# Moving the routing-weight multiplication of a decoder layer's expert stage from VectorE to GpSimd

### What does this kernel compute?

```python
topv, topi = jax.lax.top_k(probs, K)
topv = topv / jnp.sum(topv, axis=-1, keepdims=True)
cw = jnp.zeros((T, E), t.dtype).at[jnp.arange(T)[:, None], topi].add(topv)
g = jnp.einsum('td,eid->eti', t, eg_w)
u = jnp.einsum('td,eid->eti', t, eu_w)
hh = jax.nn.silu(g) * u
routed = jnp.einsum('eti,edi,te->td', hh, ed_w, cw)
shared = jax.nn.silu(t @ sg_w.T) * (t @ su_w.T) @ sd_w.T
out = x + (routed + shared).reshape(b, s, d)
```

### What does the change do?

GpSimd makes `hid`; VectorE keeps `gated` and `hh_lo` in each step. GpSimd's other work in the stage, `wm_lo` and the additions of the outer residual, is put between its multiplications, in the order of the steps.

```diff
-            for g in range(G):
-                outer_residual(g)
-            with pool.Fori(1, BODIES) as i:
-                for j in range(JB):
-                    expert_weights_low(i, j)
+            outer_residual(0)
+            def weigh(i, s, first):
+
+                n, par = MSTEPS * i + s, s % 2
+                pool.wait_ge(gated_ready, n + 1)
+                if not first or s >= 2:
+                    pool.wait_ge(hh_lo, n - 1)
+                pool.wait_ge(ld_weight[slot_of(s, first)], 32 * slot_loads(i, s, first))
+                nc.gpsimd.tensor_tensor(hid[:, par, :], weight[slot_of(s, first)][:], gated[:, par, :], ALU.mult).then_inc(hid_ready, 1)
+
+            for s in range(MSTEPS):
+                if s % JB == 0 and s // JB + 1 < G:
+                    outer_residual(s // JB + 1)
+                if not shared(s, True):
+                    weigh(0, s, True)
+                if s > MSTEPS - JB:
+                    expert_weights_low(1, s % JB - 1)
+            with pool.Fori(1, BODIES - 1) as i:
+                for s in range(MSTEPS):
+                    weigh(i, s, False)
+                    if s == 0:
+                        expert_weights_low(i, JB - 1)
+                    if s > MSTEPS - JB:
+                        expert_weights_low(i + 1, s % JB - 1)
+            for s in range(MSTEPS):
+                weigh(BODIES - 1, s, False)
+                if s == 0:
+                    expert_weights_low(BODIES - 1, JB - 1)
...
         @block.vector
...
-                if not shared(s, first):
-                    dve.wait_ge(gated_ready, n + 1)
-                    dve.wait_ge(ld_weight[slot_of(s, first)], 32 * slot_loads(i, s, first))
-                    nc.vector.tensor_tensor(hid[:, par, :], weight[slot_of(s, first)][:], gated[:, par, :], ALU.mult).then_inc(hid_ready, 1)
```

### What did one profiled run look like?

One profiled execution on the slowest core, in us unless ns is written; L12 is line 12 of the kernel. 1 busy time (PEld: TensorE's weight loads), 2 busy tenths in 40 slices (PEclk: granted clock), 3 DMA queues, 4 the chain that ended last, 5 costly groups with the idle time before them and its releaser, 6 DMA issues.

```text
span 1021.4 us, 16952 instructions
## 1 busy us (share of the span) xinstructions
PE 985.5 (96%) x6232; PEld 873.9 (86%) x6232; DVE 606.2 (59%) x1729; ACT 410.9 (40%) x1060; POOL 165.3 (16%) x136
## 2 busy tenths in 40 slices
PE   5969999999999999999999999999999999999996
PEld 3658999999999999999999888888888888888875
DVE  5665655556565565665656666565555555555566
ACT  2377533343342424434345555432242243233233
POOL 0002212122121221212113220120030020011000
PEclk9979999999999999999999999999999999999998
DMA  8000000000000000000000020141132124124112
GB/s 303 22 11 16 16 22 21 11 21 11 20 21 10 21 21 10 21 10 10 1 2 1 23 99 23 43 140 63 63 117 83 62 62 143 63 64 142 62 42 94
DMA packets 25036, 50.78 MB, mean 50 GB/s; under 512 B 4193, under 2 KB 6626, under 8 KB 24226
## 3 DMA queue, kind: packets, MB, share of 16 engines
q1 hardware_dynamic: 24994, 50.24, 15.1%
HBM read 47.99 MB, written 2.23 MB: 49 GB/s over the span
## 4 chain that ended last, share of the span: by engine, by line
PE 90%; DVE 6%; ACT 2%; issue 1%; DMA 0%; SPq 0%; POOL 0%; DVEq 0%; ACTq 0%
PE bank L320 72%; PE bank L388 6%; PE bank L469 5%; PE bank L395 3%; PE bank L333 2%; DVE stats L901 1%; PE bank L335 1%; DVE hid L1135 1%; DVE hh_lo L1139 1%; DVE gated L1125 1%; ACT hh_hi L765 1%; DMA w_row<-in_aw 0%; DVE hT_lo L958 0%; DVE xs L944 0%; PE bank L352 0%
## 5 line engine op out<-in xcount | busy, mean ns | idle before, releaser
L662 ACT ACTIVATE prob<-prob,nbias 128x128 f32<-128x128 f32 x256 | 99.7, 391 | 190.3 <-DVE nbias L1007 190.2
L320 PE MATMUL bank<-hT_hi,wm_hi 128*128 128x512 f32 x400 | 158.7, 397 | 1.1 <-ACT silu L751 1.1
L320 PE MATMUL bank<-hT_lo,wm_hi 128*128 128x512 f32 x400 | 157.5, 394 | 0.0
L320 PE MATMUL bank<-hT_hi,wm_lo 128*128 128x512 f32 x400 | 157.4, 393 | 0.0
L765 ACT ACTIVATE hh_hi<-hid 128x512 fp32r<-128x512 f32 x88 | 55.6, 631 | 205.9 <-DVE hid L1135 205.9
L817 POOL TENSOR_TENSOR prob<-prob,rinv 128x512 f32<-128x512 f32 x64 | 66.7, 1042 | 383.3 <-DVE rinv L1019 383.3
L1125 DVE TENSOR_TENSOR gated<-bank,silu 128x512 f32<-128x512 f32 x100 | 68.9, 689 | 91.0 <-PE bank L320 79.1
L320 PE MATMUL bank<-wm_hi,hh_hi 128*128 128x256 f32 x400 | 114.1, 285 | 3.5 <-DVE hh_lo L1139 3.4
L320 PE MATMUL bank<-wm_hi,hh_lo 128*128 128x256 f32 x400 | 112.9, 282 | 0.0
L320 PE MATMUL bank<-wm_lo,hh_hi 128*128 128x256 f32 x400 | 112.7, 282 | 0.0
L320 PE MATMUL bank<-hT_hi,w_qk_hi 128*128 128x512 f32 x256 | 111.1, 434 | 0.0
(11 more groups left out here) (137 smaller groups left out, 2155.4 us busy)
## 6 DMA issues: line engine op xcount, KB each, us to landing
raw_m<-in_w_moe SPq DMA_DIRECT2D x6, 1920.0 KB, 8.5
weight<-cw_rows SPq DMA_DIRECT2D x80, 128.0 KB, 3.0
raw_qk<-in_w_att SPq DMA_DIRECT2D x16, 256.0 KB, 3.1
weight<-cw_rows SPq DMA_DIRECT2D x16, 224.0 KB, 3.0
weight<-cw_rows SPq DMA_DIRECT2D x16, 192.0 KB, 2.9
weight<-cw_rows SPq DMA_DIRECT2D x16, 160.0 KB, 2.7
ctx_sb<-in_ctxT SPq DMA_DIRECT2D x4, 512.0 KB, 8.1
xT_sb<-in_xT SPq DMA_DIRECT2D x4, 512.0 KB, 8.6
```

The source lines that it names most:

```text
L320: mm = nc.tensor.matmul(out_ap, stat(a), mov(b), start=first and n == 0, stop=last and n == total - 1, **kw)
L662: ins = nc.scalar.activation(prob[:, b, :], prob[:, b, :], ACT.Exp, bias=nbias[:, b:b + 1], scale=SCALE, accum_out=rowsum[:, b:b + 1])
```

### How fast was the old version?

| | |
|---|---|
| median of 3 runs | 1023.53 us (1022.86 to 1032.44) |
| the profiled execution's own time | 1023.15 us |
| its span in the profile | 1021.4 us |
| TensorE matmul (PE) busy | 985.5 us, 96% |
| VectorE (DVE) busy | 606.2 us, 59% |
| ScalarE (ACT) busy | 410.9 us, 40% |
| GpSimd (POOL) busy | 165.3 us, 16% |
| chain that ended last | PE 90%, DVE 6%, ACT 2% |

### What did the forecast say?

TensorE was taken to set the pace, at 4.20 us an expert step; 3.5 us at three block changes plus 0.5 us for the last chain, 4 us over about 1023.5, gave 1027.5 us, between 1023.5 and 1033 us.

### Did it help?

Change in run time: +1.5%.

The changed kernel is slower: median 1041.18 us against 1023.46 us, and the measured ratio, which is not the quotient of the two medians (1.0173), is 1.0147 with a 95% interval of 1.0075 to 1.0219. The prediction of 1027.5 us had the direction, but not the size, and the measured median lies above its range.

A forecast was written before the change was run, and what follows sets the result against it.

The forecast's parts named there:

- The step of the prediction that failed: Expert stage: ordinary steps hide the chain's growth of 0.35 to 0.55 us behind about 1.1 us of slack.
- freeing VectorE brings nothing: Expert stage: the multiplication leaving VectorE, 0.69 us a step, frees no time on TensorE by itself.
- ordinary steps of the middle bodies hide it: hh_lo ends at 749.81, its first down matmul starts at 750.91; about 1.1 us of slack hides the longer chain.
- GpSimd's length: Time of hid on GpSimd: 1.0 to 1.25 us, from a product of 1.04 us and wm_lo scaled to 1.23.
- the way to a time that is not slower: If hid costs GpSimd only 1.04 us, the loop takes 4.36 us and the time stays at about 1023.5 us.
- the loop of the weight preparation: Five steps per weight block: GpSimd also makes wm_lo, so a step takes 4.55 us against 4.20; some 1.2 us stall.
- the three changes with one step of lead: Three block changes run with only one step of lead and stall, 3.5 us in all.
- the uncovered chain of the last step: End of the expert stage: the last step's chain is not covered and adds 0.5 us.

### Why was the prediction wrong in size?

**The main cause.** The multiplication takes 1.29 us on GpSimd and 0.69 us on VectorE, and it lies in a chain that TensorE waits for: gated, hid, hh_hi, hh_lo, down projection. The 0.6 us more are hidden in the ordinary steps of the middle bodies, and cost time in three other places, 12.3 us in all where the prediction had 4. In the last body the lead, that is the steps by which gate and up run ahead of the down projection, is used up in each group; there the longer chain cost 5.7 us: with these 20 multiplications back on VectorE the expert stage took 452.0 us in place of 457.7 (445.3 in the kernel before). In the steps in which GpSimd also makes the low part of the weights it cost 5.2 us: with them back on VectorE the stage took 452.5 us. The remaining 1.3 us arise in the first body. The step of the prediction that failed is that ordinary steps hide the longer chain everywhere; it holds in the middle bodies and not in the first and the last.

**Right: freeing VectorE brings nothing.** The prediction said that the 0.69 us taken from VectorE in each step frees no time on TensorE. VectorE's busy time fell from 606.2 to 545.0 us, and nowhere in the expert stage did the changed kernel gain on the one before for good.

**Right: ordinary steps of the middle bodies hide it.** The prediction read about 1.1 us of slack behind hh_lo in one step of a middle body. With GpSimd multiplying in the 45 ordinary steps of the middle bodies alone the stage took 445.5 us, 0.2 us more than before.

**Nearly right: GpSimd's length.** It was put at 1.0 to 1.25 us, and it is 1.29; the chain grew by 0.6 us and not by 0.35 to 0.55. The Trainium skill (GPSIMD Engine Reference, § 4.1 Engine selection) has GpSimd about two times slower than VectorE for elementwise operations with two inputs; the traces agree, with medians of 1288 ns and 692 ns, a factor of 1.9. The product with the inverse sums, 1.04 us, misled at the lower end of this range and as the basis of the way to a time that is not slower. In the kernel its second operand is one value for each 128 columns, where hid has two full operands; whether that makes it shorter was not tried.

**Right: the loop of the weight preparation.** The prediction had hid, hh_hi, wm_hi, wm_lo and the next hid at 4.55 us against a step of 4.20 us, and some 1.2 us of stall at each change of body. The trace of the changed kernel has 4.57 us from one hid to the next, and 1.5 and 1.6 us lost at the two changes between middle bodies.

**Mis-sized: which changes of body count.** The prediction counted the three changes with one step of lead, for 3.5 us. The last of them, into the last body, cost only 0.5 us: with the last body's multiplications back on VectorE nothing more was lost there. The one left out, from the first body with its two steps of lead, cost 1.8 us; a likely reason, not tried by itself, is that the lead shrinks to one step just there. In the first body itself 1.3 us more were lost: the silus of steps 5 and 10, which ScalarE makes behind the hh_hi of a group's last multiplication, came 0.6 us later each. The sum had no such term.

**Wrong: the last body.** This is the step that cost most. The prediction let the ordinary steps of the last body hide the longer chain as others do, and its only term there was the uncovered chain of the last step, 0.5 us. That term was right by itself: after the last silu 0.6 us were lost. But the 20 steps together cost 5.7 us. By the trace, VectorE in the first step of each group waits for the down projection of the group before, which with two steps of lead comes later (a wait of 4.39 us in the changed kernel, against 0.68 us in a middle body). Everything behind it is late then, and the engines run at the pace of their own chain until they have caught up: 2.78 us a step before, 3.42 us after, against TensorE's 4.2. They catch up 0.8 us a step instead of 1.4, and the layer norm on VectorE takes more lead. How much of the lead each of the two takes is not shown; that the longer chain costs time there is. TensorE's waits for hh_lo in the last body grew from 2.7 to 7.5 us. That it is the chain's length and not GpSimd was shown by multiplying twice on VectorE in the last body of the kernel before, with GpSimd as it was: the step became 3.38 us, the waits 7.2 us, and the stage 5.5 us longer.

**Not the cause: a shared way to memory.** One could suspect that GpSimd's multiplication slows VectorE. The median of hh_lo is 692 ns in both kernels, and in the last body no VectorE operation with two inputs from SBUF runs beside a multiplication, since hh_lo follows it.

**The sum and the median.** By these terms the change costs 12.3 us against 4 predicted, three times as much. The difference of the medians, 17.7 us, contains in addition how the executions are spread over three groups that both kernels have, some 5.3 and 9.2 us above the lowest, and that differ before the expert stage.

### What carries over to other kernels?

Before an operation goes to a slower engine with much free time, ask not for that engine's share but for the length of the chain that it lies in, and look for every stage where the consumer's lead is used up: the ends of loops, the steps with a wait for an earlier result, the steps in which the slower engine has other work in the same loop. A slack read in one ordinary step holds for such steps alone. And when the difference of two medians does not fit the traces, list the single runs, and count in the traces from the first step that the change touches.

### What did the runs show of the hardware?

**The start of TensorE.** The groups of executions come from the first stage of the program, which the change does not touch. The chain that ended last has the same work of four matmuls at 2.00 us and later at 1.06 us. In the kernel before (an execution of 1023.15 us) the 1.06 us begin at 38.78 us:

```profile
31.84 2.00 PE bank L333 x4
...
38.78 1.06 PE bank L333 x4
```

In the profiled execution with the last body back on VectorE (1039.4 us) they are still at 2.00 us at 56.95 us, the last of this work:

```profile
56.95 2.00 PE bank L336 x4
```

There ScalarE's first exponential of the attention starts 9.5 us later than in the kernel before (84.2 against 74.7 us), and so does the expert stage. In the one with the weight preparation steps back on VectorE (1035.79 us) the change comes at 51.09 us, and the stage starts 5.4 us later. This work starts at 12.7 or 12.8 us in all three.

The factor of 1.9 looks like TensorE's two clock levels (1.2 and 2.4 GHz), but the profile does not show it as such: the granted clock reads 1.00 both where four matmuls take 2.00 us and where they take 1.06 us. These are two stretches of the kernel before (stretch and length; busy us of TensorE's matmuls and weight loads, VectorE, ScalarE and GpSimd, with instructions; granted clock; DMA share and GB/s):

```profile
25.00:30.00 5.00, 5.00 (x12) 3.01 (x11) 3.78 (x14) 2.08 (x5) 0.00 (x0) 1.00 0.09 32
40.00:45.00 5.00, 5.00 (x26) 3.51 (x25) 2.38 (x11) 2.68 (x6) 2.50 (x2) 1.00 0.04 14
```

The Trainium skill (TensorE: Matmul & The Clock Gate, Part 1) says that the number of slow matmuls at a kernel's start varies from run to run, and puts the loss at under 1% of a typical kernel. The traces show that the moment varies (38.78, 51.09 and after 56.95 us), but the loss is larger here. An estimate from the traces: ahead of 38.78 us there are eight rounds of 2.72 us (these four matmuls and two more) that later take 1.49 us each, a loss of 9.8 us in the fastest group, and the slowest loses 9.5 us more, together about 1.9% of 1023 us. What sets the moment was not tried, and whether it is the clock is open.

**One of VectorE's operations stands still beside one of GpSimd's.** In the kernel before, VectorE's hh_lo took 2.10 us instead of 0.69 when it started beside a wm_lo on GpSimd (VectorE first, then GpSimd):

```profile
929.37 2.10 DVE L1139 TENSOR_TENSOR hh_lo<-hid,hh_hi 128x512 fp32r<-128x512 f32 x1
```

```profile
929.09 1.83 POOL L842 TENSOR_TENSOR wm_lo<-raw_m,wm_hi 128x768 fp32r<-128x768 f32 x1 [4.60 <-ACT wm_hi L722]
```

wm_lo ends at 930.92 and hh_lo at 931.47, 0.55 us later, so hh_lo did most or all of its 0.69 us of work after wm_lo had ended. VectorE's gated, with one input from PSUM, keeps its 0.69 us beside a wm_lo (at 926.38 us in the changed kernel, inside a wm_lo from 925.94 to 927.78). The Trainium skill (SBUF — State Buffer, § Who interferes with whom) says that a VectorE instruction with two SBUF inputs contends with a GpSimd instruction that reads SBUF, and that one with at most one SBUF input does not, outside the modes in which it uses two ports; the two cases here agree, 2.10 us and 0.69 us. The changed kernel has the same collision at its last change of body (2.10 us too), so it does not explain the difference.
